# FFN rows stored as fp16 pairs and transposed by SyncE's DMA queue, with unrolled expert loops one block deeper

## The chip, the cores and the metric

The kernel runs on one core of a Trainium2 chip. Its time is device microseconds of one execution. The engines are PE (TensorE), DVE (VectorE), ACT (ScalarE), POOL (GpSimd) and SP (SyncE). Each runs its own instruction stream in order, and they meet at semaphores. SP and ACT issue plain DMAs, POOL issues the indexed ones (gather and scatter).

## The reference

Input x is 2048 tokens of width 512. All is float32.

```
x = x + 0.5 * ffn(layernorm(x))
x = x + attention(layernorm(x))       # 4 sequences of 512 tokens, one head of 128
x = x + 0.5 * ffn(layernorm(x))       # the same weights again

ffn(xt):
  scores = softmax(xt @ router_w + router_b) + router_bias      # 16 experts in 4 groups
  keep the 2 best groups, in them the 2 best experts; gate = their scores
  y = sum over the experts of gate_e * ((silu(xt @ w1 + b1) * (xt @ w2 + b2)) @ w3 + b3)
  z = (silu(xt @ sw1 + sb1) * (xt @ sw2 + sb2)) @ sw3 + sb3     # a shared expert, width 256
  return y + z
```

## The kernel before

Tokens stand 128 to a tile, 16 tiles, in 4 groups g of 4 tiles. A float32 product of the FFN is made from fp16 parts: each operand is split into a high and a low half, and PE forms high x high, high x low and low x high (`product`). "f0" and "f1" are the normalized rows of the first and second FFN, "a" those of attention.

**From row to transposed row.** DVE normalizes a tile (`normalize`), PE transposes it in float32 into a PSUM bank (`fill_T`), ACT copies the bank as fp16 high half and issues the store of the float32 row to `xn_d` in HBM (`copy_T`), DVE subtracts for the low half (`low_part`). The halves feed the router (`router`) and the shared expert (`shared_part(l, g)`: 48 gate-up matmuls, then 32 down matmuls).

**Route.** When all 16 router tiles of a layer are done, DVE chooses experts (`route_choose`, with one exponential on ACT, `router_exp`), PE forms prefix sums (`prefix`), DVE assigns slots, PE forms a table, DVE writes indices, and POOL starts to gather. PE's own program runs shared parts 0 to 3 around this: the prefix stands behind shared part 1 in layer 1, inside part 2 in layer 0, the table inside part 3.

**Experts.** Tokens are sorted into 47 blocks of 128 rows, each of one expert; buffers of gathered rows and of outputs form a ring of 4. In step b, PE runs gate-up(b) (L834 to L841), the float32 transposes of block b+1 (L819), down(b-1) (L855 and `product`, L618) and the transpose of h(b) (L848). ACT turns the transposes into the high half (L553) and computes silu (L549); DVE makes the product h (L1188), the low half (L1202), the output copy (L1210) and the two halves of h transposed (L1192, L1193). POOL issues, for each block in turn, the gather of block b+4 (L366), once block b has been transposed, and the scatter of block b (L372), once its output copy is made. The expert's number is a register that PE loads for 12 blocks at a time, in a loop.

Last, SP loads the scattered results (`load_results`) and DVE adds them with their gates (`combine`); in layer 0 this runs into attention, where the rows of "f1" are made beside the softmax.

Of the kernel before, what the change touches and what calls it, by code (L numbers as in the profile page):

```python
# [52 lines left out]
def macaron_kernel(nc, x_in, keep_in, once_in, rw_in, w12_in, w3_in, sw12_in, sw3_in, wqkv_in, wo_in, bo_in, out):  # L53
# [3 lines left out]
    with ExitStack() as ctx:  # L57
# [51 lines left out]
        xTp = xT[:, :, :, :].rearrange("p s c n -> p (s c n)").bitcast(F16).rearrange("p (s c v n) -> p s c v n", s=3, c=KC, v=2)  # L109
# [6 lines left out]
        PIECES = [[0, 0, 4, 0, 2, 2, 2, 2], [2, 2, 2, 2, 2, 2, 2, 2], [2, 2, 2, 2, 1, 1, 1, 1], [0, 0, 0, 0, 2, 2, 2, 2]]  # L116
# [27 lines left out]
        xg = work[:, 2048:4096].rearrange("p (s n) -> p s n", s=RING)  # L144
        xgT = ex1[:, 0:1024].bitcast(F16).rearrange("p (s c v n) -> p s c v n", s=2, c=KC, v=2)
        yo = ex2[:, :].rearrange("p (s n) -> p s n", s=RING)
        e_silu = ex1[:, 1024:1280].rearrange("p (s n) -> p s n", s=2)
        e_h = ex1[:, 1280:1536].rearrange("p (s n) -> p s n", s=2)
        e_hT = ex1[:, 1536:1792].bitcast(F16).rearrange("p (s v n) -> p s v n", s=2, v=2)


        xn_slots = [xn[:, n, :] for n in range(2)] + [work[:, 2048 + n * D:2048 + (n + 1) * D] for n in range(5)]
# [4 lines left out]
        xn_d = [nc.dram_tensor(f"xn_d{l}", [T, D], F32) for l in range(2)]  # L157
# [16 lines left out]
        xn_out = [sem(f"xn_stored{n}") for n in range(7)]  # L174
# [7 lines left out]
        trlo_s = sem("transposed_low_parts")  # L182
        whi_s, wlo_s = sem("weights_high_parts"), sem("weights_low_parts")
        glo_s, ehhi_s = sem("block_low_parts"), sem("block_h_high_parts")
# [12 lines left out]
        gT_s, gTc_s = sem("block_transposed"), sem("block_transposed_copied")  # L197
# [26 lines left out]
        fills = [("f0", g, i) for g in range(G) for i in range(GT)] + [("a", 0, i) for i in range(GT)]  # L224
        for g in range(G):
            if before_scores(g):
                fills += [(*before_scores(g), i) for i in range(GT)]
            for i in range(GT):
                fills += [("p", g, i), (*beside_softmax(g), i)]
        fills += [("f1", G - 1, i) for i in range(GT)]  # L230
        TR_AT = {key: n for n, key in enumerate(fills)}

        lows = lambda n: sum(key[0] in ("f0", "f1") for key in fills[:n + 1])
        LN_TILE = {n: key for key, n in LN_AT.items()}

        XN_AT = [j % len(xn_slots) if j < NT else j % 2 for j in range(GT * len(LN_ORDER))]

        def slot_before(j):

            return [n for n in range(j) if XN_AT[n] == XN_AT[j]]  # L240

        def stores_from(slot, tiles):
            return sum(XN_AT[n] == slot and LN_TILE[n][0] != "a" for n in tiles)

# [30 lines left out]
        ring_count = lambda l, b, s: b * (16 // RING) + (ring_base(l, s) - s * (16 // RING))  # L275
# [7 lines left out]
        YIN_AT = [0, 1, 2, 3, 6, 7, 4, 5] + [0, 1, 6, 7] * 2 + [t % len(yin) for t in range(NT)]  # L283
        yin_s = [sem(f"results_loaded{n}") for n in range(len(yin))]
        yin_count = lambda n: 16 * YIN_AT[:n + 1].count(YIN_AT[n])

# [4 lines left out]
        def _(sp):  # L291
# [13 lines left out]
            xv = x_in.rearrange("(t p) n -> p t n", p=P)  # L305
# [3 lines left out]
            sp.dma_start(work[:, 0:NONCE], once_in).then_inc(once_s, 16)  # L309
            sp.dma_start(x[:, GT:2 * GT, :], xv[:, GT:2 * GT, :]).then_inc(x_s[1], 16)  # L310
            sp.dma_start(raw_sw3, sw3_in).then_inc(sw3_s, 16)
            sp.dma_start(bo[:, :], bo_in).then_inc(bo_in_s, 16)
            for g in range(2, G):
                sp.dma_start(x[:, g * GT:(g + 1) * GT, :], xv[:, g * GT:(g + 1) * GT, :]).then_inc(x_s[g], 16)

            n12 = KC * E * 2 * FI
            for n, tiles in enumerate(BEHIND):
                first, end = n * LOAD * PIECE, min((n + 1) * LOAD * PIECE, n12 - 2 * PIECE)
                sp.wait_ge(trc_s, tiles)
                sp.dma_start(w12[:, 2 * PIECE + first:2 * PIECE + end], w12_in[:, first:end]).then_inc(w12_s[n], 16)  # L320
            sp.wait_ge(trc_s, NT)
# [3 lines left out]
            for slot in range(2):  # L325
                sp.wait_ge(xn_out[slot], 16 * stores_from(slot, range(NT)))
# [5 lines left out]
            for l in range(2):  # L332
                for t in range(NT):
                    load_results(l, t)
# [3 lines left out]
        def _(pool):  # L338
# [36 lines left out]
            def rows_ready(l):  # L375
                pool.wait_ge(index_s, l + 1)
                for s in range(len(xn_slots)):
                    pool.wait_ge(xn_out[s], 16 * stores_from(s, range(NT) if l == 0 else range(len(XN_AT))))
# [63 lines left out]
        def _(act):  # L442
            def copy_T(kind, g, i):
# [6 lines left out]
                if kind in ("f0", "f1"):  # L450
                    dst = xTp[:, XT_SLOT[kind, g], :, 0, i * P:(i + 1) * P]
                if kind in ("f0", "f1"):

                    t = g * GT + i
                    slot = XN_AT[LN_AT[kind, g, i]]
                    act.dma_start(xn_d[int(kind[1])][t * P:(t + 1) * P, :], xn_slots[slot]).then_inc(xn_out[slot], 16)
# [121 lines left out]
            for i in range(2):  # L578
                copy_T("f0", 0, i)
# [814 lines left out]
```

## Time and profile before

| what | value |
| --- | --- |
| median of 3 runs | 738.44 us (737.38 to 741.23) |
| profiled execution | 738.95 us, span 737.0 us, mean granted clock 0.916 |
| PE busy | 567.8 us, 77% of the span |
| DVE busy | 501.4 us, 68% |
| POOL busy | 331.9 us, 45% |
| ACT busy | 230.5 us, 31% |
| chain that ended last | PE 58%, DVE 19%, issue 7%, DMA 6%, POOL 4%, ACT 3% |

The span runs from the first to the last instruction. The chain is followed back from the last instruction, at each step to what released it. "Issue" is time in which an engine waited for nothing that the profile shows.

### The profile page before, as it was taken

What the parts mean: (1) busy time and instruction counts of PE and PEld (TensorE: products, weight loads), DVE (VectorE), ACT (ScalarE), POOL (GpSimd) and SP (SyncE); (2) the same over time, 40 slices, a digit from 0 to 9 for tenths busy, and PEclk for the clock granted to TensorE, in tenths of its full rate; (3) what the DMA queues carried; (4) which work ended last, traced back from release to release, by engine and by line L of the source; (5) the groups of instructions that cost most, each with busy time, mean ns of one, the idle gap of its engine ahead of it and who ended that gap; (6) DMA issues with size and microseconds to landing.
All of it is one profiled execution on the core that took longest, in us unless ns stands there. A gap on an engine that the chain in (4) does not pass through costs nothing.

```text
span 737.0 us, 11533 instructions
## 1 busy us (share of the span) xinstructions
PE 567.8 (77%) x3615; PEld 363.2 (49%) x3657; DVE 501.4 (68%) x1031; ACT 230.5 (31%) x457; POOL 331.9 (45%) x296
## 2 busy tenths in 40 slices
PE   2576859449999999718879999888689999999700
PEld 1243323227676767515566756433247676767500
DVE  3988799856666767569797547289526676767557
ACT  1345635132222222203324525342232222222200
POOL 0452426464666666403122130433666666666400
PEclk9899998679999999959989999999899999999955
DMA  9775400032534530073110101100014534530089
GB/s 335 294 274 203 180 0 1 0 128 101 173 111 143 175 119 24 1 285 115 58 58 0 58 1 58 44 14 1 1 42 130 173 110 142 177 117 25 0 328 355
DMA packets 35538, 83.93 MB, mean 114 GB/s; under 512 B 8618, under 2 KB 8746, under 8 KB 34352
## 3 DMA queue, kind: packets, MB, share of 16 engines
q0 software_dynamic: 15040, 33.60, 14.1%
q1 hardware_dynamic: 13408, 37.13, 13.5%
q10 hardware_dynamic: 7056, 12.74, 4.6%
q8 instruction: 23, 0.38, 0.2%
q14 instruction: 11, 0.09, 0.0%
HBM read 61.92 MB, written 37.22 MB: 135 GB/s over the span
## 4 chain that ended last, share of the span: by engine, by line
PE 58%; DVE 19%; issue 7%; DMA 6%; POOL 4%; ACT 3%; another core or an unknown queue 2%; SPq 0%; ACTq 0%; DVEq 0%; POOLq 0%
PE bank L618 16%; PE bank L837 6%; PE bank L838 6%; PE bank L841 6%; PE bank L819 6%; DVE w L952 3%; DVE st L961 2%; DMA work<-y_d 2%; PE bank L738 2%; DMA xT<-y_d 2%; PE bank L780 2%; PE bank L772 2%; POOL shared L348 2%; PE bank L855 2%
## 5 line engine op out<-in xcount | busy, mean ns | idle before, releaser
L372 POOL DMA_INDIRECT y_d<-xT,sidx x94 | 95.4, 1014 | 88.2 <-DVE xT L1210 85.8
L366 POOL DMA_INDIRECT work<-xn_d,gidx x94 | 97.8, 1041 | 36.3 <-issue 26.7
L1202 DVE TENSOR_TENSOR xT<-bank,xT 128x512 f16<-128x512 f32 x94 | 65.0, 692 | 50.1 <-ACT xT L553 50.1
L838 PE MATMUL bank<-w,xT 128*128 x376 | 97.7, 282 | 0.0
L837 PE MATMUL bank<-w,xT 128*128 x376 | 96.9, 281 | 0.0
L618 PE MATMUL bank<-xT,sw 128*128 128x512 f16 x384 | 90.6, 396 | 3.8 <-DVE sw L952 2.2
L549 ACT ACTIVATE xT<-bank 128x128 f32<-128x128 f32 x94 | 26.0, 277 | 196.2 <-PE bank L841 196.2
L341 POOL TENSOR_TENSOR rstd<-veps,mhalf 128x4 f32<-128x4 f32 x12 | 13.4, 1120 | 146.0 <-DVE veps L970 146.0
L618 PE MATMUL bank<-w,xT 128*128 x282 | 76.2, 379 | 1.7
L1210 DVE COPY xT<-bank 128x512 f32<-128x512 f32 x94 | 64.0, 681 | 2.8 <-PE bank L618 2.8
L1188 DVE TENSOR_TENSOR xT<-xT,bank 128x128 f32<-128x128 f32 x94 | 27.1, 288 | 53.8 <-ACT xT L549 53.8
L618 PEld LDWEIGHTS bank<-xT,sw 128*128 128x128 f16 x384 | 38.2, 101 | 51.7 <-issue 9.1
L553 ACT ACTIVATE xT<-bank 128x512 f16<-128x512 f32 x94 | 56.1, 597 | 15.2 <-PE bank L819 15.2
L819 PE MATMUL bank<-keep,work 128*128 128x128 f32 x376 | 57.1, 275 | 1.9 <-issue 1.3
L841 PE MATMUL bank<-w,xT 128*128 x376 | 57.3, 276 | 0.0
L359 POOL TENSOR_TENSOR x<-x,work 128x512 f32<-128x512 f32 x32 | 43.1, 1354 | 24.1 <-ACT work L498 23.7
L627 PE MATMUL bank<-keep,xn 128*128 128x128 f32 x152 | 26.0, 310 | 33.0 <-DVE xn L986 32.7
L348 POOL TENSOR_TENSOR shared<-shared 128x512 f32<-128x512 f32 x16 | 29.1, 1821 | 46.0 <-ACT shared L484 46.0
L819 PEld LDWEIGHTS bank<-keep,work 128*128 128x128 f32 x376 | 44.6, 143 | 4.0 <-issue 2.8
L457 ACT ACTIVATE xT<-bank 128x512 f16<-128x512 f32 (+1 forms) x48 | 28.1, 596 | 53.5 <-PE bank L627 51.4
L952 DVE SCALAR_TENSOR_TENSOR w<-w 128x512 f16<-128x512 f32 x46 | 37.6, 834 | 8.7 <-ACT w L567 8.4
L627 PEld LDWEIGHTS bank<-keep,xn 128*128 128x128 f32 x152 | 21.0, 160 | 45.5 <-DVE xn L986 24.2
(183 smaller groups left out, 1107.0 us busy)
## 6 DMA issues: line engine op xcount, KB each, us to landing
w<-w_in SPq DMA_DIRECT2D x7, 1024.0 KB, 6.8
xT<-y_d SPq DMA_DIRECT2D x14, 512.0 KB, 9.1
xn_d<-xn ACTq DMA_DIRECT2D x22, 256.0 KB, 2.1
shared<-y_d SPq DMA_DIRECT2D x10, 512.0 KB, 4.5
x<-x_in SPq DMA_DIRECT2D x4, 1024.0 KB, 12.3
work<-y_d SPq DMA_DIRECT2D x8, 512.0 KB, 10.7
out<-x ACTq DMA_DIRECT2D x16, 256.0 KB, 5.5
w<-w_in SPq DMA_DIRECT2D x1, 3584.0 KB, 11.9
```

The lines of the kernel that those rows point to most:

```text
L366: pool.indirect_dma_start(xg[:, s, :], None, xn_d[l][:, :], bass.IndirectOffsetOnAxis(ap=gidx[:, b:b + 1], axis=0), bounds_check=last_toke ...
L372: pool.indirect_dma_start(y_d[l][:, :], bass.IndirectOffsetOnAxis(ap=sidx[:, b:b + 1], axis=0), yo[:, s, :], None, bounds_check=last_resul ...
L553: nc.scalar.activation(xgT[:, s, :, 0, :], bank[s][:, :].rearrange("p (c n) -> p c n", c=KC), ACT.Copy).then_inc(gTc_s, 1)
L618: ins = pe.matmul(o, lhs(l_part), rhs(r_part), start=start and l_part + r_part == 0, stop=stop and l_part == 1)
L627: ins = pe.transpose(bank[k % 2][:, c * P:(c + 1) * P], xn_slots[XN_AT[LN_AT[kind, g, i]]][:, c * P:(c + 1) * P], ident)
L819: ins = pe.transpose(bank[s][:, c * P:(c + 1) * P], xg[:, r, c * P:(c + 1) * P], ident)
L837: pe.matmul(o, xgT[:, s, c, 0, :], weights(c, 0), start=False, stop=False)
L838: pe.matmul(o, xgT[:, s, c, 0, :], weights(c, 1), start=False, stop=False)
L841: ins = pe.matmul(o, xgT[:, s, c, 1, :], weights(c, 0), start=False, stop=(c == KC - 1))
L952: ve.scalar_tensor_tensor(out=low, in0=w, scalar=WS, in1=high, op0=ALU.mult, op1=ALU.subtract).then_inc(wlo_s, 1)
L1202: ve.tensor_tensor(xgT[:, s, :, 1, :], bank[s][:, :].rearrange("p (c n) -> p c n", c=KC), xgT[:, s, :, 0, :], ALU.subtract).then_inc(glo_s, 1)
L1210: ve.tensor_copy(yo[:, r, :], bank[6 + r % 2][:, :]).then_inc(yo_s, 1)
```

## The change

A normalized FFN row is no longer transposed by PE. ACT writes the high half (`row_high`) and DVE the low half (`row_low`) beside each other in SBUF as one fp16 row of 1024, with tokens still on partitions. SP then issues a transposing DMA from that row to the transposed halves, and the store of the row to `xn_d`, now fp16 of the same number of bytes (`rows_out`). In the expert stage POOL gathers these fp16 rows, and SP issues a transposing DMA per block (`blocks_T`); PE's transposes, ACT's copies and DVE's subtractions of a block are gone. The expert loops are written out, and PE runs down(b-2) and the transpose of h(b-1) in step b. Weight and input loads move from SP's queue to ACT's. The exponential of the router moves into the shared part behind. The core of it (of the diff's pieces that say the same for `f0` and `f1`, one stands; buffers, semaphores and bookkeeping are left out; the pieces are SP's, POOL's, two of ACT, two of PE, and DVE's, in this order):

```diff
+            def rows_out(kind, g, i):
+                n, l, t = ROW[kind, g, i], int(kind[1]), g * GT + i
+                slot = ROW_AT[n]
+                sp.wait_ge(row_lo_s, n + 1)
...
+                sp.dma_start_transpose(xTp[:, XT_SLOT[kind, g], :, :, i * P:(i + 1) * P].rearrange("p v c n -> p (v c) n"),
+                                       row_slots[slot]).then_inc(row_T[slot], 16)
+                sp.dma_start(xn_d[l][t * P:(t + 1) * P, :], row_slots[slot]).then_inc(row_out[slot], 16)
+            def blocks_T(l):
+                for b in range(NB):
+                    r = b % RING
+                    sp.wait_ge(got_s[r], 16 * (ring_uses(l, b) + 1))
+                    if b >= RING:
+                        sp.wait_ge(egu_s, l * NB + b - RING + 1)
+                    sp.dma_start_transpose(xgT[:, r, :, :, :].rearrange("p v c n -> p (v c) n"), xg[:, r, :]).then_inc(gT_s[r], 16)
...
             def experts(l):
                 for b in range(NB):
                     if b + RING < NB:
-                        pool.wait_ge(gT_s, l * NB + b + 1)
+                        pool.wait_ge(gT_s[b % RING], 16 * (ring_uses(l, b) + 1))
                         gather(l, b + RING)
                     scatter(l, b)
...
+            def row_high(kind, g, i):
+                n, j = ROW[kind, g, i], LN_AT[kind, g, i]
+                slot = ROW_AT[n]
+                act.wait_ge(xn_s, j + 1)
+                if row_uses(slot, n):
+                    act.wait_ge(row_T[slot], 16 * row_uses(slot, n))
+                    act.wait_ge(row_out[slot], 16 * row_uses(slot, n))
+                nc.scalar.activation(row_slots[slot][:, 0:D], xn[:, j % 2, :], ACT.Copy).then_inc(row_hi_s, 1)
...
-            shared_part(1, 0, (), [("f1", 3, i) for i in range(GT)])
-            router_exp(1)
-            for g in range(1, G):
+            shared_part(1, 0, [("f1", 3, i) for i in range(GT)])
+            shared_part(1, 1, between=router_exp)
+            for g in range(2, G):
                 shared_part(1, g)
...
             def experts(l):
...
+                ids = experts_of(0, 4)
+                for b in range(NB + 2):
+                    if b < NB:
+                        block_gate_up(l, b, ids[b])
+                    if b % 4 == 2 and b + 2 < NB:
+                        ids += experts_of(b + 2, min(4, NB - b - 2))
+                    if b == 1:
+                        pe.wait_ge(zc_s, NT * (l + 1))
+                    if 1 <= b <= NB:
+                        block_h_T(l, b - 1)
+                    if b >= 2:
+                        block_down(l, b - 2, ids[b - 2])
...
-            shared_part(1, 0, (), [("f1", 3, i) for i in range(GT)])
-            shared_part(1, 1)
+            shared_part(1, 0)
+            shared_part(1, 1, [(), tiles(1, 3), (), ()])
...
             def experts(l):
...
+                for b in range(NB + 2):
+                    if b < NB:
+                        block_h(l, b, b % 2)
+                    if 1 <= b <= NB:
+                        block_hT(l, b - 1)
+                    if b >= 2:
+                        block_out(l, b - 2)
```

In the changed `shared_part` on ACT, `between` stands behind the second `high_part`. `block_gate_up` now waits for `gT_s[r]`, the count of the block's transposing DMA.

Where PE's instructions stand, in the steady part of the expert stage. Before, from the end of one gate-up to the next (keep with work is the transpose of the gathered rows, keep with xT that of h):

```order
L841 MATMUL bank<-w,xT 128x256 x3
L819 MATMUL bank<-keep,work 128x128 [waits block_low_parts,gathered3]
L819 MATMUL bank<-keep,work 128x128 x3
L855 MATMUL bank<-b,eoh 128x512 [waits block_out_ready,block_h_transposed_copied]
...
L848 MATMUL bank<-keep,xT 128x128 [waits block_h_transposed_copied,block_h]
L834 MATMUL bank<-b,eoh 128x256 [waits block_h,block_transposed_copied]
```

And in the changed kernel (keep with work is now the transpose of h, of the block before):

```order
L862 MATMUL bank<-w,xT 128x256 x4
L845 TENSOR_LOAD eid
L869 MATMUL bank<-keep,work 128x128 [waits block_h_transposed_copied,block_h]
L877 MATMUL bank<-b,eoh 128x512 [waits block_out_ready,block_h_transposed_copied]
...
L856 MATMUL bank<-b,eoh 128x256 [waits block_h,block_transposed3]
```

The transposes of gathered rows are gone, down stands behind the transpose of h and belongs to the block two back, the gate-up's first matmul waits on the transposing DMA, and every fourth step loads expert numbers behind gate-up.

Where ACT's router exponential (the 128x256 on work) stands in layer 1. Before, between the copies of shared part 0's outputs and the gate-up of shared part 1:

```order
L498 ACTIVATE work<-bank 128x512 [waits shared_added,shared_out_done]
L456 DMA xn_d<-xn 128x512 [waits transposed]
L457 ACTIVATE xT<-bank 128x4x128
L544 ACT_TABLE_LOAD
L544 ACTIVATE work<-work 128x256 [waits router_exp_in]
L478 ACT_TABLE_LOAD [waits shared_out_done]
L478 ACTIVATE shared<-bank,keep 128x512 [waits shared_gate_up_done]
```

And in the changed kernel, from the gate-up of shared part 1 on:

```order
L507 ACTIVATE shared<-bank,keep 128x512 [waits shared_out_done,shared_gate_up_done]
L499 ACTIVATE shared<-shared 128x512 [waits shared_mul_done]
L513 ACTIVATE shared<-bank,keep 128x512 [waits shared_mul_done,shared_gate_up_done]
L499 ACTIVATE shared<-shared 128x512 [waits shared_mul_done]
L582 ACT_TABLE_LOAD
L582 ACTIVATE work<-work 128x256 [waits router_exp_in]
L529 ACTIVATE work<-bank 128x512 [waits shared_added,shared_out_done] x4
```

It now stands behind the four activations of that part's gate-up and its two high parts (L499), which wait for POOL's products.

## Rows read from the trace of the kernel before

**Rows 1.** The page: the span, and its part 4, the chain by engine and line.
```profile
span 737.0 us, 11533 instructions
...
PE 58%; DVE 19%; issue 7%; DMA 6%; POOL 4%; ACT 3%; another core or an unknown queue 2%; SPq 0%; ACTq 0%; DVEq 0%; POOLq 0%
```

**Rows 2.** The chain in time, layer 0's experts: start us, length us, what.
```profile
163.62 0.37 PE bank L834
...
231.52 1.53 issue
...
307.75 0.82 PE bank L618 x3
```

**Rows 3.** The chain inside one expert block.
```profile
201.78 0.11 PE bank L834
...
203.35 0.44 PE bank L819 x4
...
204.65 0.11 PE bank L848
```

**Rows 4.** The timeline of one expert block: start, length, engine, line, what [idle before].
```profile
231.82 0.68 DVE L1210 COPY xT<-bank 128x512 f32<-128x512 f32 x1
232.42 0.28 DVE L1192 CAST xT<-bank 128x128 f16<-128x128 f32 x1
232.73 0.29 DVE L1193 TENSOR_TENSOR xT<-bank,xT 128x128 f16<-128x128 f32 x1
232.78 1.02 POOL L372 DMA_INDIRECT y_d<-xT,sidx  x1 [0.66 <-DVE xT L1210]
...
234.10 1.03 POOL L366 DMA_INDIRECT work<-xn_d,gidx  x1 [0.30 <-issue]
...
234.65 0.60 PE L819 MATMUL bank<-keep,work 128*128 128x128 f32 x4
...
235.16 0.29 DVE L1188 TENSOR_TENSOR xT<-xT,bank 128x128 f32<-128x128 f32 x1 [2.14 <-ACT xT L549]
```

**Rows 5.** The page's part 6, DMA issues: count, size, us to landing.
```profile
xT<-y_d SPq DMA_DIRECT2D x14, 512.0 KB, 9.1
xn_d<-xn ACTq DMA_DIRECT2D x22, 256.0 KB, 2.1
...
y_d<-xT,sidx POOLq DMA_INDIRECT x94, 2.8
```

**Rows 6.** The timeline at the start of layer 1's experts.
```profile
545.06 1.11 POOL L366 DMA_INDIRECT work<-xn_d,gidx  x1 [1.50 <-DVE gidx L1184]
...
548.72 0.63 PE L819 MATMUL bank<-keep,work 128*128 128x128 f32 x4 [1.26 <-issue]
```

**Rows 7.** Windows: busy us of each engine, granted clock, DMA share, GB/s.
```profile
300.00:350.00 50.00, 28.20 (x147) 18.06 (x147) 36.66 (x71) 9.60 (x18) 13.74 (x12) 0.80 0.42 148
```

**Rows 8.** The timeline around layer 1's router, PE first, then ACT.
```profile
456.79 10.52 PE L618 MATMUL bank<-xT,sw 128*128 128x512 f16 x48
...
480.46 0.24 PE L640 MATMUL bank<-rw,xT 128*128 128x32 f16 x3 [1.59 <-DVE xT L943]
480.68 10.52 PE L618 MATMUL bank<-xT,sw 128*128 128x512 f16 x48
...
498.68 0.38 PE L700 MATMUL bank<-b,sel_sb 128*128 128x512 bf16 x1
...
479.70 1.28 ACT L544 ACT_TABLE_LOAD   x1
482.70 0.42 ACT L544 ACTIVATE work<-work 128x256 f32<-128x256 f32 x1 [1.72 <-DVE work L1076]
...
493.30 0.63 ACT L470 ACTIVATE shared<-shared 128x512 f16<-128x512 f32 x1 [1.38 <-POOL shared L348]
```

**Rows 9.** The timeline: DVE where layer 0's route begins, PE in attention 1.
```profile
71.42 0.41 DVE L1071 SCALAR_TENSOR_TENSOR work<-bank,keep 128x256 f32<-128x256 f32 x1
...
377.52 0.26 PE L640 MATMUL bank<-rw,xT 128*128 128x32 f16 x3 [3.46 <-DVE xT L943]
```

More of the change, by code:

```diff
@@ L539, in attention, with beside @@
                         exp(g, i + 2)
-                copy_T(*beside_softmax(g), GT - 1)
+                beside(*beside_softmax(g), GT - 1)
+            def beside(kind, g, i):
+                if kind == "a":
+                    copy_T(kind, g, i)
+                else:
+                    row_high(kind, g, i)
             def router_exp(l):
@@ L644, in router, with shared_part @@
                 for c in range(KC):
[L645 removed]
+                    pe.matmul(o[:, 0:E], tokens[:, 1, c, :], rw[:, c, 0, :], start=False, stop=False)
                 ins = both(KC - 1)
                 ins.then_inc(logit_s, 1)
[L649 to L661 removed]
+            def shared_part(l, g, beside=((), (), (), ()), between=None):
                 u = SH(l, g)
[L664 removed]
                 src = xTp[:, XT_SLOT[f"f{l}", g], :, :, :]
[L666 removed]
+                for i in range(GT):
+                    rows_transposed(f"f{l}", g, i)
                 if u == 0:
@@ L673, in shared_part @@
                     for c in range(KC):
-                        ins = product(bank[3 + m % 2][:, :], lambda v: sw12[:, c, v, col:col + P], lambda v: src[:, c, v, :],
+                        ins = product(bank[3 + m % 2][:, :], lambda v: sw12[:, c, v, col:col + P], lambda v: src[:, v, c, :],
                                       c == 0, c == KC - 1)
                     ins.then_inc(gu_s, 1)
-                    for tile in share(beside_gate_up, m):
-                        fill(*tile)
+                    for tile in beside[m]:
+                        router(*tile)
                 if between:
@@ L807, in attention @@
                         out_proj(g, i - 1)
-                fill(*beside_softmax(g), GT - 1)
+                if kind == "a":
+                    fill_T(kind, group, GT - 1)
                 out_proj(g, GT - 1)
-                flush()
-            def block_T(l, b, r):
-                s = r % 2
-                pe.wait_ge(got_s[r], ring_count(l, b, r) + 16)
-                if not (l == 0 and isinstance(b, int) and b < 2):
-                    pe.wait_ge(glo_s, b + (l * NB - 1))
-                for c in range(KC):
-                    ins = pe.transpose(bank[s][:, c * P:(c + 1) * P], xg[:, r, c * P:(c + 1) * P], ident)
-                ins.then_inc(gT_s, 1)
+                if kind != "a":
+                    for i in range(GT - 2, GT):
+                        router(1, group, i)
@@ L889, in _ @@
             pe.wait_ge(keep_in_s, 16)
             for i in range(GT):
-                fill("f0", 0, i)
-            flush()
-            shared_part(0, 0, [("f0", g, i) for g in (1, 2) for i in range(GT)], [("f0", 3, i) for i in range(GT)])
-            shared_part(0, 1)
+                router(0, 0, i)
+            tiles = lambda l, g: [(l, g, i) for i in range(GT)]
+            shared_part(0, 0)
+            shared_part(0, 1, [tiles(0, 1), tiles(0, 2), (), tiles(0, 3)])
             shared_part(0, 2, between=prefix)
@@ L1235, in _ @@
             stats("f0", 0)
-            for i in range(GT):
-                normalize("f0", 0, i)
             once = lambda c, n: work[:, c:c + n]
@@ L1315, in _ @@
                 attention(g)
-            for i in range(GT):
-                normalize("f1", G - 1, i)
-                if i:
-                    low_part("f1", G - 1, i - 1)
-            low_part("f1", G - 1, GT - 1)
+            rows("f1", G - 1)
             route_choose(1)
```

391 lines of the change are left out of this document (167 added, 224 removed).

## The prediction

> **What bounds the kernel now.** I began with the page. The profiled execution took 738.95 us, its span was 737.0, and TensorE (PE) holds 58% of the chain that ended last, so the question is which stages are PE's [rows 1]. The detailed chain then shows the two expert stages. Layer 0's first expert matmul starts at 163.62 and its last ends at 307.75 + 0.82 = 308.57, 145 us for 47 blocks, or 3.08 us a block; layer 1 has the same loop, so the two hold about 290 of 737 us [rows 2]. Inside one block the chain steps from one PE line to the next with no wait. Gate-up is issued in 203.35 - 201.78 = 1.57 us, the four token transposes (L819) take 0.44, and down is issued from 203.79 to 204.65, and the transpose of h ends the block at 204.76, 2.98 in all; the rest of the 3.08 is the pause for loading expert numbers, 1.53 us every 12 blocks [rows 2, 3]. So PE sets the pace here. Behind it a longer loop runs with slack: PE, ACT, DVE, the scatter and the gather on GpSimd (POOL), and back to PE. The last view is that loop's timeline [rows 4].
>
> **What leaves PE.** Per block 0.44 us of transposes leave PE, with one ACT copy and one DVE subtraction that bound nothing. PE then needs 2.98 - 0.44 = 2.54 us a block. If nothing else became the limit, 94 blocks would save about 0.5 us each with the pause, some 45 us.
>
> **The loop that closes instead.** POOL's order is unchanged: gather(b+4), scatter(b), gather(b+5), scatter(b+1), in one queue. So gather(b+5) is queued behind scatter(b), which waits for down(b). Before, down(b) ran in step b+1; now PE runs it in step b+2, after gate-up(b+2). Before, a gathered block was wanted in the middle of step b+4, by the transposes behind gate-up(b+4); now its transposed form is wanted at the head of step b+5, with a further DMA between. The next gate-up that hangs on step b+2 is thus that of block b+5, three steps later. I add up the way from the start of gate-up(b+2) to the start of gate-up(b+5):
> - gate-up itself, 1.57 [rows 3];
> - from its last issue (L819 starts at 234.65) to the end of DVE's product, 235.16 + 0.29: 0.80 [rows 4];
> - DVE's two h parts, which stand ahead of the output copy in its queue: 232.42 to 233.02, 0.60 [rows 4] (PE's down, 0.86, lies beside it [rows 3]);
> - the output copy, 0.68, then 0.28 from its end at 232.50 to the scatter at 232.78 [rows 4];
> - scatter start to gather start, 234.10 - 232.78 = 1.32 [rows 4];
> - the gather from start to landing. No row has it alone. Below it stands the scatter's 2.8 [rows 5]; above it, at the start of layer 1, PE's first transpose follows the first gather's start by 548.72 - 545.06 = 3.66 [rows 6]. I take 3.3, nearer the upper, as that is the same instruction;
> - the transposing DMA, T, and about 0.1 for two semaphores.
>
> That is 8.65 + T for three blocks. With T = 0 it is 2.88 a block, already over PE's 2.54; it passes today's 3.08 at T = 0.6.
>
> **T.** The trace has no transposing DMA. The nearest row from below is a plain 256 KB store from SyncE or ACT hardware queues, 2.1 us from issue to landing (the same bytes, none rearranged). From above I use a 512 KB load, 9.1 us [rows 5]. I take 4.2, twice the plain store, since every 2 KB row is broken into eight 256-byte pieces and turned, and keep 2.1 and 9.1 as ends. The Trainium skill (DMA: Bandwidth & Descriptors, section "Latency and other measured facts") gives 261 GB/s for a transposing DMA with a non-contiguous middle dimension, which for 256 KB is an estimated 1.0 us of moving; by that T would sit near the low end, about 2.5, and the time near 825. No run here shows it yet. The same skill (VectorE: DVE Perf Modes, "The three transpose paths") gives 1309 ns for one 128x128 square of 2-byte elements; eight of them one after another would be an estimated 10.5 us, and that speaks against the change.
>
> With 4.2 the loop is 12.85 / 3 = 4.28 us a block. Blocks 5 to 46 run at it: 42 x (4.28 - 3.08) = +50. Blocks 0 to 4 are gathered ahead and run at PE's pace, 5 x (2.6 - 3.08) = -2.4; the pipeline drains a step later, +2. So +50 a layer, **+100** for two.
>
> Three smaller terms in the same stage. The expert numbers are now loaded every 4 blocks, between gate-up and the transpose of h, not every 12. I price one load between 0.5 and 1.5 us (the pause of 1.53 is for thirteen numbers and the loop's branch [rows 2]); at 1.0 on one step in four of the loop it adds 0.25 per three blocks, **+7** in all; the first load, for 4 numbers and not 11, gives back some 2. And PE now rests 40% of each step. Where it was about as idle, 28.20 us busy in 300 to 350, its granted clock averaged 0.80 [rows 7], which means 40% of that time at 1.2 GHz. At that mix gate-up grows from 1.57 by about 0.6, 0.2 a block, 17 in all; the rests here are short, so I take half, **+8**. Together **+113**; the bounds of T move it to +46 (2.1, no clock loss) and +250 (9.1).
>
> **The route of layer 1.** ACT's exponential of the router moves from ahead of shared_part(1,1) to behind its second high part. Today it runs at 482.70 to 483.12, two microseconds after PE began shared_part(1,1); the high part of the second half ends at 493.30 + 0.63 = 493.93, which is 13.25 after that part's gate-up began at 480.68 [rows 8]. Without fills beside its down, shared_part(1,0) shrinks from 480.68 - 456.79 = 23.9 to the 18.2 that shared_part(1,1) takes, 480.68 to 498.90, but PE is held by the routers of group 2, which wait for T (some 3 us) [rows 8]. So shared_part(1,1) starts near 478, and with four routers inside (480.68 - 480.46 = 0.22 each) its second high part ends near 492.2; with the table load of 1.28 and its own 0.42 the exponential ends near 494, 10.9 later. All that DVE and PE do next (choice, prefix, shared parts 2 and 3, table, first gather) follows it: **+11**, between 0 (if the rows were early and ACT quick) and +15.
>
> **Head and attention.** In layer 0, route_choose starts at 71.42, behind the last tile's low part [rows 9]. That tile now passes ACT, DVE, then SyncE's queue of transposes, then PE; T replaces a transpose on PE and a copy out of PSUM. The last router also moves into shared_part(0,1). I take **+6**, from 0 (DVE's weight parts cover it) to +12. In attention 1 to 3 PE already waits 3.46 us for DVE's low part ahead of the router [rows 9]; now it waits T behind that, less the four transposes that leave it (0.44 each by L819 [rows 3]): **+3**, from -5 to +10. The unrolled program itself I cost at nothing: its instructions are loaded beside the work; if that cover failed, the pauses would show as PE waiting for nothing, like the 1.53 us.
>
> **Sum**: 739 + 113 + 11 + 6 + 3 = 872. The profiled execution is 0.5 above the median of the runs shown, 738.44, so the forecast stays 872.
>
> **Rivals.**
> - Serial transposes. If SyncE's queue completes one transpose before the next moves, T is also the time per block once it exceeds the loop's third (from T = 4.35 on). At 9.1 a block costs 6.0 more, 94 x 6.0 = +565, about 1320. For it: one queue carries all 94. Against it: T would have to be twice my value, and all of it occupancy. The Trainium skill's 10.5 us would be a case of this. Chance 0.07.
> - Cheap T: at its low end of 2.1 a block takes 3.58: +46, with the route's 11 and none of the rest about 796, and 780 if the route costs nothing and attention gains its 5. Lower, down to 742, it comes only if gather and transpose overlap. Chance of 742 to 780: 0.05.
> - Faster: the three steps close in time. Its place is the way from the gather's start to the transposed block, 3.3 + T in my sum. It decides at 3 x 3.08 - 5.35 = 3.9 us: under that, PE's work rules. At 2.65 a block with loads 94 x 0.43 = 40 us come back, about 710 with the route's 11. It needs T under 0.6 where a plain store takes 2.1. Chance 0.07.
> - No change: T near 0.6 so that stages cancel; 0.02.
>
> **How the numbers follow.** The loop with T between its ends holds the rest, 0.79; it gives 780 (as worked out under cheap T) to 1010 (739 + 250 + 20). That is also the 8-in-10 range, since the cases left out add up to 0.21, some of it at the edges. About 0.5% either way is what a measurement of this kernel tells from none. Slower by more: 0.91; within: 0.02; faster: 0.07.
>
> **What would show it.** Right: PE's first expert matmul of a block waits on the transposing DMA in every step from block 5 on; a period near 4.3; POOL's scatter waits on DVE's copy for long stretches; PE near 60% busy in both expert stages; ACT's exponential of layer 1 some ten microseconds after the logits. Wrong: expert blocks near 2.6 with no wait (T or the gather is shorter than its rows); SyncE's transposes back to back with nothing waiting ahead of them (the serial rival); or a period set by POOL, whose scatter and gather now need 2.05 us a block and their gaps.

## The result, and the profile after

The changed kernel takes **906.42 us** (median of four runs, 901.08 to 916.31) against 739.45 for the kernel before in the same job. Every ratio in this text leaves out runs over 1.5% above the fastest of their kernel, here the 916.31: it is 1.2235, 95% interval 1.2126 to 1.2344. The kernel is slower, as forecast (872 us, 780 to 1010), by 167 us where I had said 133. The rows below are from a later execution of the same program (`c_after`, 900.16 us, span 897.5).

The page of the kernel after: span, busy time of the engines, PE's granted clock in 40 slices, the DMA packets, and the chain by engine and line.

```profile
span 897.5 us, 9848 instructions
...
PE 562.7 (63%) x3152; PEld 333.5 (37%) x3152; DVE 439.0 (49%) x937; ACT 175.1 (20%) x363; POOL 334.0 (37%) x296
...
PEclk9978968779889889858989999968888889687975
...
DMA packets 168606, 117.13 MB, mean 131 GB/s; under 512 B 141674, under 2 KB 141802, under 8 KB 167408
...
PE 32%; DMA 32%; DVE 21%; POOL 7%; issue 4%; ACT 2%; SPq 1%; ACTq 0%; DVEq 0%; POOLq 0%
```

Against [rows 1], PE's share of the chain fell from 58% to 32% and DMA's rose from 6% to 32%. The way to the end now runs through DMAs as long as through PE. The packets under 512 bytes went from 8618 on the page of before to 141674. Each 256 KB transpose of an expert block is some 1040 such packets: with plain copies in place of those 94 transposes (`e_blocks_plain`, below) 43916 such packets are left, and 141674 - 43916 = 97758 is 1040 for each.

One turn of the loop in layer 0's experts, from the chain in time (start us, length us, what), for comparison with [rows 2 to 4]:

```profile
237.67 0.28 PE bank L856
...
239.27 0.85 PE bank L862 x4
240.13 0.37 PE bank L869
240.49 0.43 PE bank L877
240.92 1.14 PE bank L656 x3
...
242.08 0.70 DVE xT L1221
...
243.05 1.02 POOL y_d L388
...
244.38 3.45 DMA work<-xn_d,gidx
...
247.84 3.65 DMA xT<-work
...
251.54 0.28 PE bank L856
```

This is the way that the prediction added up: gate-up, down, output copy, scatter, gather, transposing DMA, and the gate-up three blocks later. It takes 251.54 - 237.67 = 13.87 us. Behind the wait three blocks run one after another, since their gathers stand closely behind one another on POOL, so the wait shows once in three blocks. Gate-up's first matmul (L856) waits most for it:

```profile
L856 PE MATMUL bank<-b,eoh x47: 272/273/421, 178.1 to 376.6; 128*128 128x256 bf16 x47
its engine sat idle before it (us, times) until:
  DMA xT<-work: 61.0, 15
```

That is layer 0's line in the view of one source line: 15 waits for 47 blocks, 4.07 us each. They stand before blocks 5, 8, 11 and so on, in every third step. From the first to the last gate-up a block takes (376.6 - 178.1) / 46 = 4.32 us; in layer 1 4.50.

The stages, each from the start of a first or last instruction: "head" ends with the first expert gate-up, an expert stage with the start of its last scatter, and "between" holds combine, attention and the next route.

```
                head   experts 0 (us/block)  between  experts 1 (us/block)  tail   span
before         163.6    148.3    3.08         239.4    147.5    3.08         38.2   737.0
c_after        178.1    204.9    4.32         262.8    213.6    4.50         38.1   897.5
e_shift1       181.6    164.1    3.43         262.6    167.3    3.50         38.1   813.7
e_shallow      190.4    168.6    3.54         261.2    173.0    3.63         38.1   831.3
e_shift2       190.5    145.4    3.02         261.0    146.1    3.04         38.1   781.1
e_blocks_plain 191.4    195.7    4.11         261.3    194.4    4.08         38.9   881.7
e_shift2_plain 184.3    130.2    2.69         261.9    131.8    2.73         38.4   746.6
e_best2        176.9    145.4    3.02         260.8    149.2    3.10         38.5   770.8
```

So of the 160.5 us between the two spans, the experts hold 56.6 + 66.1 = 122.7, "between" 23.4, the head 14.5.

### The profile page after: what moved, and what is told of

It is laid out like the page before. It is cut to its first block, busy times and chain, and to the rows that moved or that the text cites. A ratio compares the mean times of both kernels' runs of the same rounds, so it can differ in the third digit from the quotient of the medians.

```text
span 914.2 us, 9810 instructions
## 1 busy us (share of the span) xinstructions
PE 565.1 (62%) x3114; PEld 339.9 (37%) x3152; DVE 437.8 (48%) x937; ACT 174.9 (19%) x363; POOL 334.0 (37%) x296
## 2 busy tenths in 40 slices
DMA packets 168606, 117.13 MB, mean 128 GB/s; under 512 B 141674, under 2 KB 141802, under 8 KB 167408
## 4 chain that ended last, share of the span: by engine, by line
PE 33%; DMA 31%; DVE 17%; POOL 8%; issue 5%; ACT 3%; another core or an unknown queue 1%; SPq 1%; ACTq 0%; DVEq 0%; POOLq 0%
DMA xT<-work 14%; PE bank L656 11%; DMA work<-xn_d,gidx 10%; POOL y_d L388 4%; PE bank L862 3%; PE bank L860 3%; PE bank L859 3%; DVE w L967 3%; DVE xT L1221 2%; POOL shared L364 2%; PE bank L773 2%; DVE st L976 2%; DMA work<-y_d 2%; PE bank L766 2%; PE bank L808 2%
## 5 line engine op out<-in xcount | busy, mean ns | idle before, releaser
L1206 DVE TENSOR_TENSOR work<-work,bank 128x128 f32<-128x128 f32 x94 | 27.1, 288 | 283.5 <-ACT work L587 283.5
L856 PE MATMUL bank<-b,eoh 128*128 128x256 bf16 x94 | 30.5, 325 | 143.6 <-DMA xT<-work 134.0
L859 PE MATMUL bank<-w,xT 128*128 x376 | 111.8, 323 | 0.0
L860 PE MATMUL bank<-w,xT 128*128 x376 | 111.6, 322 | 0.0
L382 POOL DMA_INDIRECT work<-xn_d,gidx x94 | 97.8, 1040 | 36.3 <-issue 26.9
L587 ACT ACTIVATE work<-bank 128x128 f32<-128x128 f32 x94 | 26.0, 277 | 399.3 <-PE bank L862 399.3
L656 PE MATMUL bank<-w,work 128*128 x282 | 88.3, 428 | 5.5 <-issue 4.8
L856 PEld LDWEIGHTS bank<-b,eoh 128*128 128x128 bf16 x94 | 10.4, 110 | 169.8 <-DMA xT<-work 150.2
L862 PE MATMUL bank<-w,xT 128*128 x376 | 71.1, 323 | 0.0
L859 PEld LDWEIGHTS bank<-w,xT 128*128 128x128 f16 x376 | 42.4, 113 | 17.5 <-issue 3.9
L862 PEld LDWEIGHTS bank<-w,xT 128*128 128x128 f16 x376 | 43.6, 116 | 10.6
L860 PEld LDWEIGHTS bank<-w,xT 128*128 128x128 f16 x376 | 42.8, 114 | 10.9 <-issue 0.2
L682 PE MATMUL bank<-rw,xT 128*128 128x32 f16 x128 | 9.5, 181 | 59.1 <-DMA xT<-work 40.6
L656 PEld LDWEIGHTS bank<-w,work 128*128 128x128 f16 x282 | 31.1, 110 | 31.5 <-issue 12.7
L723 PE MATMUL bank<-sw,shared 128*128 128x512 f16 x64 | 27.2, 426 | 24.6 <-ACT shared L499 22.7
## 6 DMA issues: line engine op xcount, KB each, us to landing
work<-y_d SPq DMA_DIRECT2D x8, 512.0 KB, 10.5
```

The source lines that it names most:

```text
L382: pool.indirect_dma_start(xg[:, s, :], None, xn_d[l][:, :], bass.IndirectOffsetOnAxis(ap=gidx[:, b:b + 1], axis=0), bounds_check=last_toke ...
L656: ins = pe.matmul(o, lhs(l_part), rhs(r_part), start=start and l_part + r_part == 0, stop=stop and l_part == 1)
L723: pe.matmul(o, lhs[:, 0, :], rhs[:, 0, :], start=(f == 0), stop=False)
L856: pe.matmul(o, eoh[:, b:b + 1].to_broadcast([P, P]), b12[:, :], start=True, stop=False)
L859: pe.matmul(o, xgT[:, r, 0, c, :], weights(c, 0), start=False, stop=False)
L860: pe.matmul(o, xgT[:, r, 0, c, :], weights(c, 1), start=False, stop=False)
```

## The experiments

The theory: the way over POOL's queue (scatter, gather behind it, transpose) closes over three steps of PE and sets the pace. The rivals: the transposes' own rate, in SyncE's queue or the DMA engines; PE's clock, which is lower behind the waits. Each run below is of the changed kernel with the edit shown.

**c_after**, no edit.

> The changed kernel once more, unchanged. Both theories: 898 to 912 us, three blocks every 14.3 us in both expert stages, experts 0 from first gate-up to last landing about 216 us, the way to the first expert matmul about 183 us.

900.16 us, as expected. Most turns of layer 0 took 13.8 to 13.9 us, a little under the 14.3 expected; with the first and last blocks, which wait less, three blocks come to 13.0 us on the mean, in layer 1 to 13.5.

**e_shift1 and e_shift2**: POOL scatters one or two blocks later, so a gather hangs on an older step (the lines of both, in one).

```
-                for b in range(NB):
+                for b in range(NB + LATER):      # LATER = 1, 2
                     if b + RING < NB:
                         pool.wait_ge(gT_s[b % RING], 16 * (ring_uses(l, b) + 1))
                         gather(l, b + RING)
-                    scatter(l, b)
+                    if b >= LATER:
+                        scatter(l, b - LATER)
```

> GpSimd issues the scatter of block b-1, not of block b, behind the gather of block b+4, so a gather hangs on a step of PE one earlier. Loop theory: the same way of 12.6 to 14.3 us now spans four blocks, 3.15 to 3.6 a block instead of 4.76; with 42 blocks of each layer on it, 84 x 1.16 to 1.6 = 97 to 135 us less: 770 to 810 us. Rate theory (SyncE's queue of transposes or the DMA engines with their small packets can't take more than one block in 4.7 us): nothing changes in the stage, 895 to 910 us. Clock theory (PE at its low level, not the waits, makes the blocks long): 895 to 910 us as well, since PE's work is the same.

> As before, but two blocks later: the loop spans five blocks. Loop theory: 12.6 to 14.3 over five is 2.5 to 2.9 a block, which PE's own work (about 2.7 with its loads of expert numbers) meets or hides: 84 x 2.0 = 168 us less, 737 us, 725 to 755. PE's waits for the transposing DMA in the expert stages are all but gone. Rate theory: 890 to 910 us. Clock theory: 890 to 910 us.

Measured 823.64 us (ratio 1.1166, 1.1085 to 1.1246) and 782.24 us (1.0603, 1.0547 to 1.0659). Not one byte, transpose or matmul is different, and 83 and 124 us are gone. Neither the rate nor the clock alone can be the cause of 4.4 us a block. With one block more the way of 13.5 spans four: 3.4, and 3.43 to 3.50 is measured. PE's long waits now stand before blocks 6, 10, 14 and so on, in every fourth step, as the count of steps asks. The whole time still stayed 14 us over the upper end of my range. With two blocks it should have been 2.7 a block, but 3.03 was measured, and the time stayed 27 us over the upper end. Another limit has taken over. In the windows of `e_shift2` (busy us of PE, PEld, DVE, ACT, POOL, then granted clock, DMA share, GB/s):

```profile
230.00:270.00 40.00, 33.15 (x228) 22.45 (x227) 18.08 (x52) 3.33 (x12) 27.09 (x27) 0.96 1.02 224
270.00:300.00 30.00, 22.89 (x165) 15.72 (x164) 12.76 (x36) 2.49 (x9) 17.36 (x17) 1.00 1.02 218
```

The share of the DMA engines is 1.02: they are full, at 218 to 224 GB/s. And the chain there shows longer DMAs than in `c_after` (these are the ones that were waited for; the median transpose from 230 to 300 took 4.6 us):

```profile
258.12 4.92 DMA work<-xn_d,gidx
...
263.05 5.80 DMA xT<-work
...
281.49 5.04 DMA work<-xn_d,gidx
...
286.55 6.45 DMA xT<-work
```

**e_shallow**: PE and DVE one step less deep, in the order of before; POOL as changed. This is PE's loop; DVE's is changed alike.

```
-                for b in range(NB + 2):
+                for b in range(NB + 1):
...
-                    if b == 1:
+                    if b >= 1:
+                        block_down(l, b - 1, ids[b - 1])
+                    if b == 0:
                         pe.wait_ge(zc_s, NT * (l + 1))
-                    if 1 <= b <= NB:
-                        block_h_T(l, b - 1)
-                    if b >= 2:
-                        block_down(l, b - 2, ids[b - 2])
+                    if b < NB:
+                        block_h_T(l, b)
```

> TensorE and VectorE run the expert blocks one step less deep, in the order of the kernel before (gate-up of b, down of b-1, transpose of h of b); the transposing DMAs and GpSimd's queue stay as changed. Loop theory: down(b) stands in step b+1 again, so the way of about 13.5 us spans four blocks, about 3.4 to 3.5 a block as in e_shift1: 815 to 835 us. Rate theory (the DMA engines or SyncE's queue set the pace of 4.5 by themselves): 895 to 910 us.

831.72 us (1.1238, 1.1149 to 1.1327), 3.54 to 3.63 a block. Taking back the step that the change added to PE's order gives back 75 of the 167 us. That step had taken the loop from four steps to three; the scatter one block later gives the fourth back from the other side.

**e_blocks_plain**: the 94 transposes of expert blocks become plain copies (the experts see rows that aren't transposed).

```
-                    sp.dma_start_transpose(xgT[:, r, :, :, :].rearrange("p v c n -> p (v c) n"), xg[:, r, :]).then_inc(gT_s[r], 16)
+                    sp.dma_start(xgT[:, r, :, :, :].rearrange("p v c n -> p (v c) n"),
+                                 xg[:, r, :].rearrange("p (a n) -> p a n", n=P)).then_inc(gT_s[r], 16)
```

> The expert blocks' transposing DMA is replaced by a plain copy of the same 256 KB on the same queue, into the same slots (the expert input isn't transposed, so the experts compute something else). Loop theory: only T shrinks, from 3.8 us to about 2.1 (a plain store's time), 1.7 per three blocks, 84 x 0.57 = 48 us less: 858 us, 845 to 870. Rate theory: the transposes' packets are the limit, so the stage falls to PE's pace: 735 to 790 us.

880.33 us (1.1915, 1.1836 to 1.1994): less gain than either theory gave, but of the loop's size. The plain copy lands in 2.6 us, not in the 2.1 that I took, and the transpose in 3.8:

```profile
xT<-work SPq DMA_DIRECT2D x94, 256.0 KB, 2.6
```

(part 6 of this run's page) and, in the DMA view of `c_after` from 230 to 300 us,

```profile
y_d<-xT,sidx POOLq DMA_INDIRECT x16, 2.8
work<-xn_d,gidx POOLq DMA_INDIRECT x16, 3.4
xT<-work SPq DMA_TRANSPOSE x15, 3.8
```

So 1.2 us of T leave per three blocks, 84 x 0.4 = 34 us, and 26 us is what the medians differ by. Most of the 1.2 is SyncE's own time to issue: 1.23 us for a transpose (at 247.84 in `c_after`), 0.47 for a copy (at 252.94 in `e_blocks_plain`). At three steps T counts by a third, and the transposes' packets are no limit yet: the DMA share of `c_after` is 0.63 to 0.67 from 260 to 340.

**e_shift2_plain**: the same copies in `e_shift2`.

> e_shift2 with the blocks' transposing DMA replaced by a plain copy of the same bytes (the expert input isn't transposed). In e_shift2 the blocks came every 3.03 us and the 16 DMA engines showed a share of 0.93 to 1.02. If the DMA engines with the 256-byte packets are the second limit: their share falls under 0.9, gather and copy land in under 4 and 3 us, a block takes 2.6 to 2.75, which is GpSimd's scatter and gather (2.66) or PE; 94 x 0.3 = 28 us less than e_shift2: 745 to 765 us. If GpSimd's queue or PE's clock sets the 3.03: 775 to 790 us, the same as e_shift2.

747.91 us (1.0142, 1.007 to 1.0215), 2.69 and 2.73 a block. The DMA share from 240 to 280 is 0.79 where it was 1.02, with more bytes in a second:

```profile
240.00:280.00 40.00, 36.11 (x258) 25.05 (x260) 20.15 (x58) 4.16 (x15) 29.21 (x29) 1.00 0.79 259
```

So what the transposes take of the DMA engines is the second limit of the expert stage, at about 3.0 us a block; it lies under the loop of the changed kernel, and shows only when that is opened. Whether it is their small packets or the turning isn't told apart, since the copy takes both away. SyncE's queue is not it: from 240 to 275 in `e_shift2` it issues a transpose in 1.23 to 1.84 us. The full engines are also why `e_shift2`, with the loop open, has expert stages hardly faster than before: 3.02 to 3.04 a block, where [rows 2] had 3.08.

**e_rows_plain**: the 32 transposes of FFN rows become plain copies, the expert blocks' stay (router and shared expert see rows that aren't transposed).

```
-                sp.dma_start_transpose(xTp[..., i * P:(i + 1) * P].rearrange("p v c n -> p (v c) n"), row_slots[slot]).then_inc(row_T[slot], 16)
+                sp.dma_start(xTp[..., i * P:(i + 1) * P].rearrange("p v c n -> p (v c) n"),
+                             row_slots[slot].rearrange("p (a n) -> p a n", n=P)).then_inc(row_T[slot], 16)
```

> The transposing DMAs of the FFN rows (32, both layers) become plain copies of the same bytes; those of the expert blocks stay (router and shared expert see rows that aren't transposed, so the routes differ, but 47 blocks run all the same). If the transposes' small packets hold up the head: the DMA share from 25 to 100 us falls, route_choose starts at 80 to 88 instead of 95 to 105, and attention gets back 4 x 1: 875 to 890 us. If the rows only stand behind the loads in the same DMA engines, whatever their packets: route_choose within 5 us of before, 893 to 908 us.

895.34 us (1.2125, 1.2059 to 1.2192), 11 us under the changed kernel. route_choose starts at 91.4, within 6 of the 92.5 and 97.5 of the two profiles of the changed kernel, and "between" is 261.4 against 262.8. In head and attention most of the loss is thus not the turning. Small packets as the cause are not tested: 141164 under 512 bytes are left of 141674, for these copies still go in pieces of 256 bytes, since a tile fills 128 of the 512 columns. In attention a transpose lands in 3.1 us and a plain copy in 3.0 (medians of 12 in the DMA view of 440 to 560 in either run):

```profile
xT<-shared SPq DMA_TRANSPOSE x12, 3.1
```

```profile
xT<-shared SPq DMA_DIRECT2D x12, 256.0 KB, 3.0
```

**e_head**: the loads of x of groups 1 to 3 (group 1's stands in SP's queue, the others' in ACT's) and of the attention bias are issued behind the first four rows.

```
-            sp.dma_start(x[:, GT:2 * GT, :], xv[:, GT:2 * GT, :]).then_inc(x_s[1], 16)
...
                     rows_out("f0", g, i)
+                if g == 0:
+                    sp.dma_start(x[:, GT:2 * GT, :], xv[:, GT:2 * GT, :]).then_inc(x_s[1], 16)
...
             row_high("f0", 0, 3)
+            for g in range(2, G):
+                act.dma_start(x[:, g * GT:(g + 1) * GT, :], xv[:, g * GT:(g + 1) * GT, :]).then_inc(x_s[g], 16)
```

> The loads of x of groups 1 to 3 and of the attention bias are issued behind the first four rows instead of ahead of them. If the first rows wait for these loads in the DMA engines: first store lands in under 5 us (12 now), PE's first router at 20 instead of 26, its first shared gate-up at 30 instead of 38 to 42, the first expert matmul 8 to 12 us earlier than 178 to 190: 888 to 897 us. If the bytes of the weights or VectorE's splits of them set the head: first rows early all the same, but route_choose and the experts where they were, 898 to 910 us.

904.18 us (1.2227, 1.2151 to 1.2304). The first gate-up starts at 31.39 instead of 37.91, but x of group 1 then comes late, the later rows meet the loads, and one store on the chain takes 18.83 us:

```profile
43.32 18.83 DMA xn_d<-work
```

route_choose starts at 97.2, no earlier. The jam has moved.

**e_late_weights**: five of eight weight loads behind the last row.

```
-        LOAD, BEHIND = 4, [4, 5, 6, 7, 8, 10, 12, 14]
+        LOAD, BEHIND = 4, [4, 5, 6, 16, 16, 16, 16, 16]
```

> Five of the eight 1 MB loads of expert weights (the last five) are issued behind the last FFN row of layer 0 instead of behind rows 7 to 14. If the bytes in the shared DMA engines hold up the rows of the head (27 MB by 100 us, against 21 MB by 75 us before the change): the stores of the rows land sooner, route_choose starts 10 to 18 us earlier than 92 to 97, and the experts start 6 to 15 us earlier: 885 to 897 us. If the rows' own latency (four row slots recycled through store and transpose) holds up the head, or the late weights hold up the splits: route_choose or the first expert matmul within 4 us of before, 898 to 908 us.

906.12 us (1.2241, 1.2187 to 1.2296), route_choose at 102.7. The DMA share fell to 0.28 between 45 and 60 us (1.10 in `c_after`), so full engines there were not the only hold. The first rows still met the loads of x (a store of 11.94, a transpose of 13.13), and now the weights met the last row's transpose:

```profile
88.18 14.07 DMA xT<-work
```

**e_shift2_exp**: `e_shift2`, with ACT's exponential of layer 1 behind the first high part.

```
                     if m == 2:
                         high_part(0)
+                        if between and l:
+                            between(l)
...
-                if between:
+                if between and not l:
```

> e_shift2, and in layer 1 ACT's exponential of the router stands behind the first high part of shared_part(1,1) instead of behind the second. If its place in ACT's order is what put the route of layer 1 back: the exponential starts 6 to 8 us earlier after the start of shared_part(1,0), and so does the first gate-up of layer 1: 773 to 777 us against 782. If VectorE's or TensorE's work behind it hides the place: 780 to 784 us.

779.69 us, with runs from 765.13 to 786.44: the total can't tell it. The traces can. From the first gate-up activation's table load of shared_part(1,0) to the exponential it is 511.85 - 485.28 = 26.57 us, where `e_shift2` has 530.75 - 499.81 = 30.94: 4.4 earlier. To the first gate-up of layer 1's experts it is 95.5 against 97.1, so 1.6 us arrive. I expected 6 to 8.

**e_best**: the edits of `e_late_weights` and `e_shift2_exp` together, on `e_shift2`.

> The three together: scatters two blocks later, the earlier exponential, the late weights. If each part gives what it gives alone: 782 - 7 - 10 = 765 us, 755 to 772, still slower than before the change. For it to beat 738 the head and the attention would have to lose nothing, which nothing so far speaks for.

782.32 us (1.0558, 1.0532 to 1.0585), nothing gained over `e_shift2`, where I had expected 765.

**e_best2**: `e_shift2_exp`, and bulk loads kept away from the three places where rows waited 12 to 14 us in the runs above.

```
-        LOAD, BEHIND = 4, [4, 5, 6, 7, 8, 10, 12, 14]
+        LOAD, BEHIND = 4, [8, 9, 10] + 5 * [NT + 1]
...
-            for i in range(2):
+            for i in range(GT):
                 row_high("f0", 1, i)
+                if i == 1:
+                    for g in range(2, G):
+                        act.dma_start(x[:, g * GT:(g + 1) * GT, :], xv[:, g * GT:(g + 1) * GT, :]).then_inc(x_s[g], 16)
...
             def router_exp(l):
+                if l == 0:
+                    load_weights(NT + 1)
...
```

> The scatters two blocks later and the earlier exponential as before; in the head no bulk load is in flight while rows of layer 0 are transposed at the three places that waited 12 to 14 us: x of groups 2 and 3 is loaded behind the rows of group 1, ACT makes the high parts of all of group 1 ahead of the first gate-up, three weight loads start behind rows 8 to 10, the other five behind the last row's router. If bulk loads in flight at those places are what the head lost: PE's first router under 20 us, first gate-up near 30, no idle stretch of 18 us on VectorE, route_choose at 75 to 85 and the first expert matmul at 163 to 175: 757 to 770 us. If the chain of rows through ACT, VectorE, SyncE's queue and four slots holds the head by itself: route_choose at 92 or later, 776 to 785 us. Either way slower than 738 before the change.

772.94 us (1.0465, 1.0406 to 1.0523), the lowest median of those that compute the whole (two runs of `e_shift2_exp`, 765.13 and 773.47, were as fast), and outside both ranges that I gave, between them. route_choose starts at 84.3, where eight profiles with an unchanged head have 92.5 to 105.0. The first expert matmul starts at 176.9, where those have 178.1 to 191.4. Part of the gain goes again because the splits now wait for the late weights:

```profile
85.55 9.03 DMA w<-w_in
```

It doesn't beat the kernel before, and no run here does. A version that keeps TensorE's transposes for the rows and uses the DMA for expert blocks alone wasn't tried.

## Why the prediction was right, and where its sizes were off

**The loop** was the right mechanism: three steps, closed over POOL's queue. The prediction's steps against the turn shown above:

```
gate-up                                       1.57 predicted   240.13 - 237.67 = 2.46
to the output copy (0.80 + 0.60)              1.40             242.08 - 240.13 = 1.95
output copy and gap                           0.96             243.05 - 242.08 = 0.97
scatter to gather                             1.32             244.38 - 243.05 = 1.33
gather to landing                             3.3              247.84 - 244.38 = 3.46
T and semaphores                              4.3              251.54 - 247.84 = 3.70
sum                                          12.85                              13.87
```

POOL's pair was exact, the gather within 0.2, T a little short of the 4.2 taken. That T was twice a plain store's time, a guess; that it came so close is in part luck. The term that failed is that of PE's clock, **+8**. Right behind a wait gate-up's first matmuls come every 0.11 us, then every 0.21: 237.96, 238.07, 238.18, 238.30, 238.43, 238.63.

```profile
237.96 0.11 PE bank L859
...
238.43 0.21 PE bank L859
```

That is 256 columns at 2.4 GHz, then at 1.2. The granted clock (third number from the end) is 0.87 in `c_after` from 260 to 300, and from 300 to 340 too, where the kernel before had 1.00 from 200 to 300:

```profile
260.00:300.00 40.00, 25.49 (x152) 17.05 (x151) 12.21 (x36) 2.22 (x8) 17.23 (x18) 0.87 0.67 161
```

```profile
200.00:250.00 50.00, 48.21 (x356) 34.99 (x359) 33.38 (x82) 14.26 (x33) 33.38 (x33) 1.00 0.41 135
```

With most of the waits gone (13.8 us in layer 0 where `c_after` has 61.0), `e_shift2` has 0.96 and 1.00 again. The mean sounds mild, but the slow matmuls are the first block of a bunch, the one on which the loop hangs. In layer 0 gate-up of blocks 5, 8, 11 and so on to 41 took 2.33 to 2.85 us, that of most others 1.42. The down behind it is slow too, and ends later than DVE's two parts of h, which the prediction had on the way, with down beside them; the output copy waits 0.79 us for it:

```profile
242.08 0.69 DVE L1221 COPY xT<-bank 128x512 f32<-128x512 f32 x1 [0.79 <-PE bank L656]
```

Together 0.89 + 0.55 = 1.44 us in this turn. At a third of that for 84 blocks it is 40 us, not 8; this is a sum, no run takes the low clock away alone. I had halved the price because the waits would be short, and had priced the gate-up on the way at the mean clock of a stage. (At 0.80 it grows to 1.57 / 0.80 = 1.96, by 0.4; the 0.6 in the prediction was a slip.) Against it stand 84 x (0.6 - 0.16) / 3 = 12 us less for gather and T, and the 7 for loads of expert numbers, of which the turn shows none, though its first block, 14, has one. That is 113 - 8 + 40 - 12 - 7 = 126; measured are 122.7.

I also said that PE would wait at every step from block 5 on. It waits once in three, because the three gathers of a turn follow closely.

**T beside its two cited figures.** The Trainium skill ("DMA: Bandwidth & Descriptors", section "Latency and other measured facts") gives 261 GB/s, which would be an estimated 1.0 us of moving for 256 KB; the trace has 3.8 us from issue to landing, so by that figure most of T would be something other than moving. When the engines were full in `e_shift2` all that they moved came to 218 to 224 GB/s. The Trainium skill ("VectorE: DVE Perf Modes", "The three transpose paths") gives 1309 ns for one square, and eight of them one after another would be an estimated 10.5; the trace does not bear that estimate out for one DMA over eight squares.

**The route of layer 1, +11.** From the start of shared_part(1,0), 542.06, to the first gate-up, 645.8, it is 103.7; before 551.33 - 456.79 = 94.5 (the first gate-up of layer 1, and the start in [rows 8]). So +9.2. The exponential stands where I said:

```profile
575.39 0.63 ACT L499 ACTIVATE shared<-shared 128x512 f16<-128x512 f32 x1 [1.37 <-POOL shared L364]
576.03 1.28 ACT L582 ACT_TABLE_LOAD   x1
577.33 0.42 ACT L582 ACTIVATE work<-work 128x256 f32<-128x256 f32 x1
```

577.33 - 542.06 = 35.3 against 25.9 before [rows 8]: 9.4 later, 10.9 forecast. But putting it 4.4 earlier in `e_shift2_exp` gave 1.6 at the experts, so its place is one part of several, and "all that DVE and PE do next follows it" was too strong.

**Attention, +3.** Measured from the last scatter's landing to shared_part(1,0): 542.06 - 385.07 = 157.0, before 456.79 - 314.0 = 142.8, so +14.2, more than the +10 I had allowed. The chain shows where: four times PE's routers wait out a whole DMA.

```profile
450.46 3.23 DMA xT<-shared
...
489.62 4.17 DMA xT<-shared
...
524.49 3.11 DMA xT<-shared
...
538.72 3.07 DMA xT<-shared
```

These add up to 13.6 us. I had T in the text but weighed it against work that leaves PE, which was not what ended last. `e_rows_plain` has four such waits too, of 2.93 to 3.59: what costs is a trip through the queue, whether it turns the row or not.

**The head, +6.** Measured 14.5 in `c_after`, the least of the eight profiles with this head; the most is 28, and +12 was as far as I had gone. I had weighed T alone, at its quiet value. In the head it isn't quiet:

```profile
14.42 12.09 DMA xn_d<-work
...
27.00 10.63 DMA xT<-work
```

A store of a row takes 12.09 us and a transpose 10.63, both on the chain, while x and the weights load. The queue itself is held up: SyncE takes 6.52 us to issue the second row's transpose (from 15.03) and 6.15 the fourth's (from 27.00), where 1.23 is usual when little else loads. Row slots come free late, ACT's high parts queue behind a gate-up that waits for the fourth row, and DVE stands still for 14.49 us (to 43.13). `e_best2`, with the loads kept away from these places, has route_choose 8 to 21 us earlier, which supports it. What part is the loads, what the order of ACT's queue (it changed both), and why route_choose comes in two groups (91 to 98, and 103 to 105) in runs of like heads, stays open.

**The rivals.** Serial transposes at 9.1 us: no, blocks come every 3.02 in `e_shift2`. Faster: its condition was gather and T together under 3.9 us; they take 7.2. Cheap T: 2.6, a plain copy's, is the least of any run here, and even that leaves 880.

## What to carry to other kernels

When work goes from an engine to a queue, count how many steps lie between the wait and the work that it feeds, and price the whole way round; deepening a pipeline on one engine shortens that count for a ring that it shares with others. Two instructions swapped in a third engine's queue (the scatter two blocks later) gave back 124 of 167 us here, at no cost in bytes. A DMA that takes the place of a transpose and a copy costs its trip through the queue at every place where it stands alone on the path, and several times that where bulk loads run.

## What the runs showed that I had not expected

- The transposing DMA of 128 x 1024 fp16 took 3.8 us in the expert stage, a median of 4.6 and up to 6.5 with the DMA engines full, and 10.6 to 14.1 beside bulk loads; a plain copy of the same bytes 2.6. Issuing it holds SyncE's queue for 1.23 us, issuing the copy for 0.47.
- The DMA engines are full at 218 to 224 GB/s with transposes in the mix, and at a share of 0.79 move 259 GB/s without them.
- After waits of about 4 us PE's matmuls of 256 columns ran at 0.11 us for 0.8 us or less, then at 0.21 for the rest of the block, and at the fast pace again in the next one.
